# A graph network kernel on one core: counting by digit one-hots, records beside layernorm, deeper buffers in the layers

### What does this kernel compute?

```python
edge_index = jnp.stack([src, dst])
h = jnp.maximum(_layernorm(x, axis=-1), 0.0)
x = x + _L0_gnn_ref(h, edge_attr_20, edge_weight, src, dst, ...)
h = jnp.maximum(_layernorm(x, axis=-1), 0.0)
x = x + _L1_gnn_ref(edge_index, edge_type_16, h, W, root, bias)

# _L0_gnn_ref
h = x @ W_in2f
Wij = ssp(f_ij @ W_filt1 + b_filt1) @ W_filt2 + b_filt2
x_ij = h[idx_j] * (Wij * rcut_ij[:, None])
agg = segment_sum(x_ij, idx_i, n_atoms)
out = ssp(agg @ W_out1 + b_out1) @ W_out2 + b_out2

# _L1_gnn_ref, three times
agg = segment_sum(x[src], tgt * R + edge_type, N * R).reshape(N, R, d)
agg = agg / jnp.clip(cnt, 1.0, None)
out = einsum('nrd,rdo->no', agg, W_r) + x @ root_r + bias_r
```

### What was edited?

The three first blocks become one. The block numbers of 212,500 keys are split into a digit of sixteens and a digit of units; VectorE compares pieces of 208 columns with each digit, and TensorE multiplies the two one-hots, summing into one PSUM tile. Key loads are spread over two queues, turned fields are copied by ScalarE and VectorE in turn. The records run on ScalarE, POOL (the subtractions that VectorE did) and the transfers, with four buffers; counting, tables and layernorm run on VectorE and TensorE. Layernorm uses `bn_stats` and Newton steps for the root, and the padded copy of `x` in HBM is gone. In the layers the gathered rows have four buffers, indices come for two groups at once and ahead, the four tiles of a group are summed into one window that is first cleared by a matmul and added by one addition, and layer 0 builds its weighted one-hot from the keys.

```diff
-                    for b in range(NB):
-                        wait(e, s_cnt, 2 * b - 1)
-                        e.tensor_scalar(junk[:, 0], dkey[:, :], float(b), None, ALU.is_equal, ALU.add,
-                                        accum_out=cnt[:, 0, b:b + 1]).then_inc(s_cnt, 1)
-                        wait(e, s_cnt, 2 * b)
-                        e.tensor_scalar(junk[:, 1], skey[:, :], float(b + 1), None, ALU.is_equal, ALU.add,
-                                        accum_out=cnt[:, 1, b:b + 1]).then_inc(s_cnt, 1)
+                    for q in range(2 * PIECES):
+                        n, p = divmod(q, PIECES)
+                        wait(e, s_cnt, q - 1)
+                        cols = slice(p * PIECE, (p + 1) * PIECE)
+                        for v in range(NHI):
+                            e.tensor_scalar(high_hot[q % 2][:, :, v, :], folds(tens, n, cols), float(v), None, ALU.is_equal)
+                        for v in range(16):
+                            ins = e.tensor_scalar(low_hot[q % 2][:, :, v, :], folds(units, n, cols), float(v + n), None, ALU.is_equal)
+                        ins.then_inc(s_hots, 1)
...
+                    # TensorE
+                    for q in range(2 * PIECES):
+                        n, p = divmod(q, PIECES)
+                        e.wait_ge(s_hots, q + 1)
+                        for t in range(PIECE // FOLD):
+                            mm = e.matmul(ps_h[0:NHI * FOLD, n, :], high_hot[q % 2][:, t, :, :].rearrange("p v c -> p (v c)"),
+                                          low_hot[q % 2][:, t, :, :].rearrange("p u c -> p (u c)"),
+                                          start=(p == 0 and t == 0), stop=(p == PIECES - 1 and t == PIECE // FOLD - 1))
+                        mm.then_inc(s_cnt, 1)
...
+            # ScalarE, records
+            def split_high(e, g, b, n, first, stored, was):
+                e.wait_ge(*first)
+                wait(e, stored, was)
+                e.activation(stacks[b][:, 0:n, 0:3 * NRBF].rearrange("p n (s f) -> p n s f", s=3),
+                             group_of(b, n).unsqueeze(2).broadcast_to([P, n, 3, NRBF]), ACT.Copy).then_inc(s_hi, 1)
+                settle(e)
+                e.activation(rec[b][:, 0:n, WORDS:REC], aux[:, bass.ds(g * n, n), :], ACT.Copy).then_inc(s_rec, 1)
+            def split_middle(e, g, b, n):
+                e.wait_ge(s_r1, g + 1)
+                e.activation(stacks[b][:, 0:n, 3 * NRBF:5 * NRBF].rearrange("p n (s f) -> p n s f", s=2),
+                             rest[b % 2][:, 0:n, :].unsqueeze(2).broadcast_to([P, n, 2, NRBF]), ACT.Copy).then_inc(s_mid, 1)
+            # POOL, records (VectorE before)
+            def rest_of_high(e, g, b, n):
+                e.wait_ge(s_hi, g + 1)
+                wait(e, s_low, g - 1)
+                e.tensor_tensor(rest[b % 2][:, 0:n, :], group_of(b, n), stacks[b][:, 0:n, 0:NRBF], ALU.subtract).then_inc(s_r1, 1)
+            def rest_of_middle(e, g, b, n):
+                e.wait_ge(s_mid, g + 1)
+                e.tensor_tensor(stacks[b][:, 0:n, 5 * NRBF:ONES], rest[b % 2][:, 0:n, :],
+                                stacks[b][:, 0:n, 3 * NRBF:4 * NRBF], ALU.subtract).then_inc(s_low, 1)
...
+                    # VectorE, layernorm, in the same block behind the tables
+                    e.wait_ge(s_x, 32)
+                    for m in range(NBP):
+                        ins = e.bn_stats(stats[:, m, :], xs[:, m, :])
...
                 # the layers: POOL
-                            e.wait_ge(s_idx, n + 1)
-                            wait(e, s_prod, n - 1)
+                            if b % 2 == 0:
+                                e.wait_ge(s_idx, I0 + 4 * i + b // 2 + 1)
+                            wait(e, s_prod, G0 + g - DEEP + 1)
                             settle(e)
                             for k in range(G):
+                                at = b % 2 * G + k
                                 e.indirect_dma_start(
-                                    out=got[h][:, k, :], out_offset=None, in_=yrows,
-                                    in_offset=bass.IndirectOffsetOnAxis(ap=idx[h][:, k:k + 1], axis=0)).then_inc(s_got[h], 16)
+                                    out=got[b % DEEP][:, k, :], out_offset=None, in_=yrows,
+                                    in_offset=bass.IndirectOffsetOnAxis(ap=idx[b // 2][:, at:at + 1], axis=0))\
+                                 .then_inc(s_got[b % DEEP], 16)
...
                 # ScalarE
+                        def indices(q, ring):
+                            wait(e, s_prod, G0 + 2 * (q - 3))
+                            settle(e)
+                            e.activation(idx[ring][:, :], row[:, bass.ds(q * (2 * G), 2 * G)], ACT.Copy).then_inc(s_idx, 1)
...
                 # VectorE
-                            for k in range(G):
-                                add_tile(e, n, k, block16, ps_a[h], s_add, acc)
+                            at = acc[:, bass.ds(block16 * (P // R), G * P)]
+                            e.tensor_tensor(at, at, ps_a[b % 2][:, :], ALU.add).then_inc(s_add, 1)
...
-                                e.tensor_tensor(hotw[h][:, :, :], node[h][:, :, :], over_width(weight[:, :], P), ALU.mult)\
-                                 .then_inc(s_hot, 1)
+                                for k in range(G):
+                                    ins = e.tensor_scalar(hotw[h][:, k, :], iota[:, 0:P], loc[:, bass.ds(g * G + k, 1)],
+                                                          weight[:, k:k + 1], ALU.is_equal, ALU.mult)
+                                ins.then_inc(s_hot, 1)
...
                 # TensorE
+                            slot = slot_values(e, 0, g)
+                            wait(e, s_add, G0 + g - 1)
+                            clear_window(e, ps_a[h][:, :])
                             ...
-                                mm = e.matmul(ps_a[h][:, k, :], got[h][:, k, :], hotw[h][:, k, :], start=True, stop=True)
+                                mm = e.matmul(ps_a[h][:, bass.ds(slot[k], P)], got[b][:, k, :], hotw[h][:, k, :],
+                                              start=False, stop=True, skip_group_check=True)
```

More of the change, by code:

```diff
@@ L1 @@
+import math
 from contextlib import ExitStack
@@ L57, in gnn_kernel @@
     GROUPS = T // G
+    DEEP = 4
+    NHI, FOLD = -(-NB // 16), 16
+    PIECES = 8
+    PIECE = TE // PIECES
+    HOT = (NHI + 16) * PIECE // 2
+    ARENA = max(7 * CHUNKS * G * P, 2 * HOT + TE + NBP * P)
+    assert TE % PIECES == 0 and PIECE % FOLD == 0 and NHI * FOLD <= P
+    assert 2 * NB + 5 <= 512 and all((m + G) * 3 * P // 2 <= ARENA - NBP * P + (m + 3 * G) * P for m in range(0, NB, G))
     CH = 440 if T % 440 == 0 else T // 4
     assert NB * G <= 512 and T % CH == 0 and CH <= 512 and E + P < AHEAD and NB < 256
-    assert REST % G == 0 and REST > 0 and FULL == NG - 1 and T * P >= E + P * NB and CH % G == 0
+    assert REST % G == 0 and REST > 0 and FULL == NG - 1 and T * P >= E + P * NB and CH % G == 0 and GROUPS % (2 * DEEP) == 0
     def dram(name, shape, dt=F32):
@@ L199, in gnn_kernel @@
         loc = sb("loc", [P, T])
-        row = sb("row", [P, T])
+        row = sb("row", [P, T + 4 * G])
         typ = sb("typ", [P, T])
@@ L234, in over_width @@
             return ap.unsqueeze(2).broadcast_to([ap.shape[0], G, width])
[L238 to L242, removed]
-        with ExitStack() as c:
[L244 to L253, removed]
+        messages = ExitStack()
@@ new lines, in gnn_kernel @@
+            turn = [psum(f"turn{h}", [P, G * P], c=c) for h in range(2)]
+            prod = [psum(f"prod{h}", [P, G * P], c=c) for h in range(2)]
+            ps_tr = [turn[h][:, :].rearrange("p (k f) -> p k f", k=G) for h in range(2)]
+            ps_hf = [prod[h][:, :].rearrange("p (k f) -> p k f", k=G) for h in range(2)]
+            ps_b, ps_o = prod[0][:, 0:CH], prod[1][:, 0:CH]
+            ps_h = psum("ps_h", [P, 2, 16 * FOLD], c=c)
+            totals = psum("totals", [P, 512], c=c)
+            ps_row = totals[:, 0:2 * NB].rearrange("p (n b) -> p n b", n=2)
@@ new lines, in gnn_kernel @@
+            ps_col, ps_u = totals[:, 2 * NB:2 * NB + 4], totals[:, 2 * NB + 4:2 * NB + 5]
+            ranks = psum("ranks", [P, RG, NB], c=c)
+            hot = [flat[4 + h].bitcast(BF16)[:, 0:G * NB].rearrange("p (k b) -> p k b", k=G) for h in range(2)]
+            rank = flat[0][:, 0:G * NB].rearrange("p (k b) -> p k b", k=G)
+            posf = [sb(f"posf{h}", [P, G], c=c) for h in range(2)]
+            pos = [sb(f"pos{h}", [P, G], I32, c) for h in range(2)]
+            fin = [sb(f"fin{b}", [P, WIDE, G, NRBF], c=c) for b in range(DEEP)]
@@ new lines, in gnn_kernel @@
+            rest = [sb(f"rest{h}", [P, WIDE * G, NRBF], c=c) for h in range(2)]
+            rec = [sb(f"rec{b}", [P, WIDE * G, REC], c=c) for b in range(DEEP)]
+            stacks = [rec[b][:, :, 0:WORDS].bitcast(BF16) for b in range(DEEP)]
+            tail = sb("tail", [P, MSG], c=c)
```

(158 more changed lines are left out.)

647 lines of the change are left out of this document (270 added, 377 removed).

### What did one profiled run look like?

How to read it: one execution, slowest core, us unless ns; L and a number is a source line. 1 busy time by engine, 2 the same in 40 slices (tenths; PEclk the granted TensorE clock), 3 DMA queues, 4 the chain that set the end, 5 groups by cost and what they waited for, 6 DMA issues and landing times. The chain is left out here.

```text
span 11740.4 us, 249594 instructions
## 1 busy us (share of the span) xinstructions
PE 7423.4 (63%) x41916; PEld 5387.3 (46%) x41917; DVE 6808.4 (58%) x20561; ACT 3928.2 (33%) x12334; POOL 6886.3 (59%) x7052
## 2 busy tenths in 40 slices
PE   0005989888889888777777766676666544444443
PEld 0004767776667633555555543444444333333333
DVE  7726777777779854666666653444444344444443
ACT  0155888888830033333333332222222200000000
POOL 0002777777730001777777766777777667777775
PEclk9999898999989989777777777667777755555555
DMA  0163333333347655344444354444444521111115
GB/s 15 49 195 83 75 75 75 75 76 75 75 101 188 153 195 201 97 98 97 98 97 97 97 87 99 101 101 102 100 102 101 89 53 52 52 51 52 52 52 81
DMA packets 1057683, 1090.20 MB, mean 93 GB/s; under 512 B 470848, under 2 KB 814249, under 8 KB 1044836
## 3 DMA queue, kind: packets, MB, share of 16 engines
q0 software_dynamic: 225280, 456.18, 19.4%
q1 hardware_dynamic: 705635, 575.33, 16.2%
q10 hardware_dynamic: 126720, 58.18, 2.0%
HBM read 567.09 MB, written 528.35 MB: 93 GB/s over the span
## 5 line engine op out<-in xcount | busy, mean ns | idle before, releaser
L1641 POOL DMA_INDIRECT got<-relation_products,idx x5280 | 5139.4, 973 | 3153.3 <-issue 1541.4
L1747 PE MATMUL ps_a<-hotw,got 128*128 128x128 f32 x10560 | 2390.0, 397 | 2825.8 <-DMA got<-relation_products,idx 2764.2
L1747 PEld LDWEIGHTS ps_a<-hotw,got 128*128 128x128 f32 x10560 | 2048.0, 289 | 3540.3 <-issue 1779.0
L1088 POOL DMA_INDIRECT messages_by_src_block<-msg,pos x1760 | 1743.7, 991 | 1630.6 <-ACT msg L998 1066.2
L1111 DVE TENSOR_TENSOR acc<-acc,ps_a 128x128 f32 x3520 | 1010.0, 287 | 2006.2 <-PE ps_a L1747 1594.9
L1738 PE MATMUL ps_y<-wl,hT 128*128 x1760 | 1407.3, 893 | 0.0
L1111 DVE TENSOR_TENSOR acc_odd<-acc_odd,ps_a 128x128 f32 x1760 | 505.0, 287 | 1253.5 <-PE ps_a L1747 953.2
L1655 DVE TENSOR_SCALAR hotw<-iota,loc,wgt 128x128 f32<-128x128 f32 x3520 | 1004.7, 357 | 183.3 <-issue 170.5
L1613 ACT ACTIVATE idx<-row 128x4 int32 (+1 forms) x1320 | 270.9, 205 | 2359.1 <-DMA got<-relation_products,idx 2329.3
L1602 ACT ACTIVATE yst<-ps_y 128x512 f32<-128x512 f32 x880 | 525.4, 597 | 501.3 <-issue 376.1
L1055 PE MATMUL ps_g<-hf,nodeT 128*128 x5280 | 654.8, 238 | 0.0
(11 more groups left out here) (234 smaller groups left out, 12505.7 us busy)
## 6 DMA issues: line engine op xcount, KB each, us to landing
relation_products<-yst SPq DMA_DIRECT2D x880, 256.0 KB
relation_products<-yst SPq DMA_DIRECT2D x100, 1024.0 KB, 3.9
got<-relation_products,idx POOLq DMA_INDIRECT x5280, 2.5
rec<-edges_by_dst_block SPq DMA_DIRECT2D x1760, 33.5 KB
msg<-messages_by_src_block SPq DMA_DIRECT2D x880, 64.5 KB, 2.0
msg<-messages_by_src_block ACTq DMA_DIRECT2D x880, 64.5 KB, 2.0
edges_by_dst_block<-rec SPq DMA_DIRECT2D x103, 536.0 KB, 3.5
messages_by_src_block<-msg,pos POOLq DMA_INDIRECT x1760
```

What stands on the lines that cost most here:

```text
L1088: e.indirect_dma_start(out=msgs, out_offset=bass.IndirectOffsetOnAxis(ap=pos[h][:, k:k + 1], axis=0), in_=msg[h][:, k, :], in_offset=None, ...
L1641: e.indirect_dma_start(out=got[h][:, k, :], out_offset=None, in_=yrows, in_offset=bass.IndirectOffsetOnAxis(ap=idx[h][:, k:k + 1], axis=0) ...
L1747: mm = e.matmul(ps_a[h][:, k, :], got[h][:, k, :], hotw[h][:, k, :], start=True, stop=True)
```

### What were the times without the change?

| | before |
|---|---|
| median of 3 runs | 11715.76 us (11712.03 to 11723.79) |
| profiled execution | 11742.2 us, its span 11740.4 us |
| busy PE / VectorE / ScalarE / POOL | 7423.4 / 6808.4 / 3928.2 / 6886.3 us |
| granted TensorE clock, mean | 0.766 |

### What was expected?

The prediction took three blocks run in turn to bound the time before the first scatter, and POOL the layers. Its sum was 11716 - 660 - 265 = 10791 us, predicted as 10,790 us, range 10,630 to 10,960.

### What happened to the run time?

Change in run time: -7.4%.

The kernel after takes 10858.48 us (median of 3 runs, 10858.2 to 10865.64) against 11715.76 us: the ratio is 0.9263, 95% interval 0.9248 to 0.9278. The prediction was 10,790 us with a range of 10,630 to 10,960 us.

The account below looks back on a forecast made before the run.

Parts of the forecast that it names:

- the first scatter would move from about 1065 to about 400 us: Before the first message scatter: sorting, records and layernorm, formerly in turn, would run beside each other, saving 660 us.
- counting 75 us: VectorE's counting before the first scatter: 368 comparisons of 208 elements and small products, 45 to 105 us, entered as 75.
- records at 2.4 us a step: Records on ScalarE, POOL and DMA: 104 steps, 250 us from about 90 us on, ending near 350 us.
- VectorE's arm ending near 380 us: VectorE's line before the first scatter: fields 90, counts 75, maps 50, layernorm 150 us, with waits, ends near 380 us.
- Layernorm was put at 150 us: Layernorm's share of VectorE's line before the first scatter, estimated at 150 us.
- The old counting was put at 387 us: VectorE before the change: 98 passes of 1886 ns for each of two keys, about 387 us with accumulator reads.
- the scatter stage isn't touched: The scatter stage behind POOL's wait for its first message was said to be untouched by the change.
- POOL is the bound in the layers: In the layers: 5280 gathers are busy 5139 us, plus 1541 us of issue, 0.30 us each, that buffers don't remove.
- four buffers and early indices take 240 of 369 us of waits: In the layers: of POOL's about 369 us waiting for indices and products, these would take most, 240 us.
- VectorE's single addition brings nothing: In the layers: the single addition takes work from VectorE, which isn't the bound; no saving was entered for it.
- fewer collisions in layer 0 give 25 us: Layer 0: some gathers take 1.31 us instead of 0.94; less collision there may give 25 us.
- The forecast's way to end slower: In the layers: VectorE's new work pattern stretches every gather to 1.31 us, adding 1,800 us, about 12,590 us; slower had chance 0.03.

### Why was the prediction nearly right, and which terms were off?

The main cause of the measured outcome is the stretch ahead of the first scatter of messages: 654 of the 884 us between the two traces. It has two arms, the records and VectorE's line of counting, tables and layernorm, which were in line and now run beside each other. On VectorE, 196 counting passes of 1.89 us that took 354 us from first to last (111 to 465 us) became digits and one-hots that take 74 us (93.5 to 167 us); with the passes alone put back into the joined block the first scatter came 243.6 us later. The records, which took 380 us by themselves, now run on ScalarE, POOL and DMA beside VectorE's arm; with the records alone put back behind layernorm the scatter came 211.8 us later. Both effects are shown by these runs. A third is read from the two traces and was not run alone: the records themselves take 245 us instead of 380 us, with a DMA share of 1.00 at 301 GB/s where it was 0.62 at 194 GB/s. Their four buffers and their move to other engines came together, so which of them did it is open. The three do not add up to the 654 us, because each run puts back one part while the others stay. Taken in line from the two traces, the 654 us are: counting 280 us shorter, the block of records out of the line 386 us, the work ahead of counting 18 us shorter, tables and layernorm together 30 us longer (layernorm 139 us before, 159 us after, and 128 us where no subtraction of POOL runs beside it).

Point by point, what was forecast and what came:

- That the first scatter would move from about 1065 to about 400 us, saving 660 us: 1067.2 to 413.1 us, 654 us. The terms held as well: counting 75 us (74), records at 2.4 us a step and 250 us in all (245, though they began at 116 us and not near 90 us), VectorE's arm ending near 380 us (378.8). Layernorm was put at 150 us and took 159 us. The old counting was put at 387 us, as 196 passes and their reads one behind the other; in the trace before it took 354 us, since each pass starts 0.08 us before the last one ends. The sum didn't use that figure.
- That the scatter stage isn't touched: it took 2303.8 us after 2311.1 us.
- That POOL is the bound in the layers and that 0.30 us of issue before each gather stays: within layer 1 a group of four gathers takes 5.01 us (1,118 gathers in 1400 us), which is 4 x (0.95 + 0.30) us and little more.
- That four buffers and early indices take 240 of 369 us of waits: this is the step that failed, in its size. The 369 us of waits were idle time minus what is put down to issue and to the first gather; but each gather that has another releaser carries the same 0.30 us. Counted as 5280 x 0.30 = 1584 us of issue, 326 us of waits were there, and 174 us are left, of which 73 us lie between the layers (36.9 and 36.3 us, 30.1 and 28.1 us before). So 152 us were taken, where 240 us were forecast. With two buffers of gathered rows put back, the gathers' idle time rose by 101 us, and the layers took 88 us longer; the rest is the early indices and what else changed there, and was not run alone.
- That VectorE's single addition brings nothing, as VectorE isn't the bound: with four additions put back and the clearing matmul dropped, the ratio to the kernel before was 0.924 (0.9224 to 0.9255), where the kernel after has 0.9263 (0.9248 to 0.9278), and layer 1 issued 1,117 gathers in 1400 us, where the kernel after issued 1,118.
- That fewer collisions in layer 0 give 25 us: the gathers' busy time fell by 83 us, so this term was too small by 58 us. Layer 0's mean went from 1026 to 977 ns (87 us in 1,760 gathers), while those of layers 1 and 2 lie at 945 to 949 ns in both kernels.
- The drain was left out of the sum: from the last gather's end to the end of the kernel it is 82 us, where it was 69 us before. With four buffers up to four groups are still to land when POOL has issued its last one; with two buffers put back it was 69 us again.
- The forecast's way to end slower, every gather stretched to 1.31 us, did not come: the mean of a gather fell from 973 to 958 ns.

The sum in the traces is 654 + 7 + 223 us where 660 + 265 us were forecast. That the 223 us of the layers came so near to 265 us is in part luck: 88 us too many in the waits and 58 us too few in the collisions nearly cancel. Between 884 and 925 us lie 41 us; the other 27 of the 68 us between 10,790 and 10,858 us lie in the base: the terms were read from a profiled execution that was 26 us slower than the median from which they were subtracted, and no row shows where those 26 us lay.

A collision here is a gather that takes longer while VectorE runs certain instructions. Which ones can be read from layer 0's timeline. The plain one-hot is the comparison of a row of column numbers with the local `dst` of a group's tiles (`node<-iota,loc`). First before: a gather that starts while VectorE is in the multiplication of one-hot and weight, or in the plain one-hot, takes 1.31 and 1.34 us; one that starts 0.11 us ahead of the plain one-hot, and in the course of an addition, takes 0.94 us.

```profile
5600.14 0.29 DVE L1111 TENSOR_TENSOR acc<-acc,ps_a 128x128 f32 x1
5600.33 0.94 POOL L1641 DMA_INDIRECT got<-relation_products,idx  x1 [0.30 <-issue]
5600.44 0.69 DVE L1674 TENSOR_TENSOR node<-iota,loc 128x512 bf16<-128x512 f32 x1
...
5607.89 0.69 DVE L1696 TENSOR_TENSOR hotw<-node,weight 128x512 f32<-128x512 bf16 x1
5608.09 1.31 POOL L1641 DMA_INDIRECT got<-relation_products,idx  x1 [0.30 <-ACT idx L1613]
...
5610.79 0.69 DVE L1674 TENSOR_TENSOR node<-iota,loc 128x512 bf16<-128x512 f32 x1
5610.96 1.34 POOL L1641 DMA_INDIRECT got<-relation_products,idx  x1 [0.30 <-issue]
```

Then after: in the addition 0.94 us, in the plain one-hot 1.16 us, and in the four comparisons that now make the weighted one-hot 0.97 us.

```profile
5000.43 0.69 DVE L1742 TENSOR_TENSOR acc<-acc,ps_a 128x512 f32 x1 [2.11 <-PE ps_a L1827]
...
5000.91 0.94 POOL L1719 DMA_INDIRECT got<-relation_products,idx  x1 [0.30 <-issue]
...
5005.56 0.68 DVE L1751 TENSOR_TENSOR node<-iota,loc 128x512 bf16<-128x512 f32 x1
...
5005.90 1.16 POOL L1719 DMA_INDIRECT got<-relation_products,idx  x1 [0.30 <-issue]
...
5008.16 1.11 DVE L1773 TENSOR_SCALAR hotw<-iota,loc,weight 128x128 f32<-128x128 f32 x4
5008.61 0.97 POOL L1719 DMA_INDIRECT got<-relation_products,idx  x1 [0.30 <-issue]
```

Over all of layer 0 before, 326 gathers had the multiplication running 0.12 us after their start and took 1255 ns in the mean, 192 had the plain one-hot and took 1162 ns, 417 had an addition and took 944 ns. After, 376 had the four comparisons and took 952 ns, and 298 the plain one-hot, at 1121 ns. So the comparisons hardly collide and the multiplication did, for 101 us (326 x 0.31 us). With the multiplication alone put back, only 28 us of those came back: there 223 gathers met it, at 1086 ns. How often two engines meet depends on how their paces fall together, and that part is open.

The Trainium skill, "SBUF — State Buffer", section "Who interferes with whom", says that a VectorE instruction with two SBUF inputs contends with a GpSimd instruction that reads SBUF, and one with a single SBUF input outside the two-port modes does not. The trace agrees: multiplication and plain one-hot have two SBUF inputs, while the addition takes one from PSUM (944 ns). The comparisons take one from SBUF, beside scalars (952 ns); whether they ran in a two-port mode no run here shows.

### What carries over to other kernels?

Where a chain of blocks runs in line on different engines, look at what each block leaves idle before making one faster: joining them hid 212 us that no shorter instruction would have, and it was worth that much because both arms had been brought to nearly the same end, 362 and 379 us. Before buffers are added, take the issue gap of every instruction off the idle time (here 5280 x 0.30 us), as only the rest can go. Work taken off an engine with slack, as by the single addition, isn't found again in the time.

### What did the runs show of the hardware that was not expected?

Towards the end of each layer the gathered rows land more slowly, and this begins while POOL is still issuing. In the kernel after a group's products start 1.7 us (median) after its last gather; from about the 427th of a layer's 440 groups on they fall behind, and in layer 2 the last groups start 6.2 to 6.9 us apart, where groups follow at 5.0 us ahead of that. The kernel before does the same from the same group on (6.4 to 6.9 us apart in layer 2). Windows of the kernel after ahead of that point and behind it show the DMA engines going from a share of 0.18 at 52 GB/s to 0.90 at 39 GB/s (columns: us, then busy us and counts of PE, PE's weight loads, VectorE, ScalarE and POOL, granted clock, DMA share, GB/s); in the kernel before they go from 0.20 at 51 GB/s to 0.90 at 39 GB/s. The timeline of TensorE has the last four groups.

```profile
10600.00:10680.00 80.00, 41.68 (x144) 30.06 (x144) 27.55 (x80) 1.67 (x8) 60.50 (x65) 0.50 0.18 52
10715.00:10745.00 30.00, 11.69 (x41) 8.05 (x40) 8.95 (x25) 0.63 (x3) 22.69 (x25) 0.50 0.90 39
```

```profile
10773.72 2.07 PE L1827 MATMUL ps_a<-hotw,got 128*128 128x128 f32 x8 [4.06 <-DMA got<-relation_products,idx]
...
10780.45 2.07 PE L1827 MATMUL ps_a<-hotw,got 128*128 128x128 f32 x8 [4.13 <-DMA got<-relation_products,idx]
...
10787.25 2.07 PE L1827 MATMUL ps_a<-hotw,got 128*128 128x128 f32 x8 [4.19 <-DMA got<-relation_products,idx]
...
10794.10 2.07 PE L1827 MATMUL ps_a<-hotw,got 128*128 128x128 f32 x8 [4.25 <-DMA got<-relation_products,idx]
```

What is special about these groups stands in the code: the edges fill about 1,709 of the 1,760 tiles, by estimate (212,500 / 128, and half a tile for each of 98 blocks), which is 427 groups. Tiles behind them read records that the kernel sets to row 0, so each of their gathers asks for the same row 128 times. That this slows them fits the end of every layer in both traces, but no run here changed it. It costs about 22 us in layer 2 of the kernel after (13 groups in 87 us instead of 65 us), and the change doesn't touch it.

Subtractions on POOL slow the normalising instruction of layernorm on VectorE (`hn`): it takes 549 ns in the mean beside them and 340 ns without. The two subtractions take 807 and 821 ns beside all of VectorE's work there and 778 ns without; which of VectorE's instructions slows them was not run alone.
